# Expert layer over sorted rows: the first layer one tile ahead of the second, four weight buffers

**Profile.** One profiled execution on the slowest core, in us unless ns is written; L12 is line 12 of the kernel. 1 busy time (PEld: TensorE's weight loads), 2 busy tenths in 40 slices (PEclk: granted clock), 3 DMA queues, 4 the chain that ended last, 5 costly groups with the idle time before them and its releaser, 6 DMA issues. The chain is left out here.

```text
span 1753.1 us, 29376 instructions
## 1 busy us (share of the span) xinstructions
PE 1160.1 (66%) x8325; PEld 755.3 (43%) x8325; DVE 878.5 (50%) x2281; ACT 541.0 (31%) x1310; POOL 927.5 (53%) x830
## 2 busy tenths in 40 slices
PE   5379999998721118657147898988986660048886
PEld 4346666665211105445113454544443460037775
DVE  5746666665967962111145556565662470013432
ACT  2246666665100113212012222323221230024443
POOL 4844433331400467777659786776870227734443
PEclk9879999999655558878668999999998555579998
DMA  2120000000610003333342334343344473323221
GB/s 68 32 99 1 1 0 0 0 0 1 166 33 0 6 25 78 66 66 49 44 83 44 65 65 77 52 75 55 71 82 78 132 225 83 81 78 88 81 85 31
DMA packets 172486, 103.79 MB, mean 59 GB/s; under 512 B 104262, under 2 KB 165074, under 8 KB 171281
## 3 DMA queue, kind: packets, MB, share of 16 engines
q1 hardware_dynamic: 148578, 81.67, 20.6%
q0 software_dynamic: 22016, 21.10, 6.1%
q10 hardware_dynamic: 1839, 0.36, 0.1%
HBM read 53.95 MB, written 50.21 MB: 59 GB/s over the span
## 5 line engine op out<-in xcount | busy, mean ns | idle before, releaser
L1828 POOL TENSOR_TENSOR oa_prod_pool<-oa_q,oa_k 128x1680 f32<-128x1680 f32 (+7 forms) x128 | 297.5, 2358 | 17.1 <-PE oa_p_sc L1902 7.9
L665 ACT ACTIVATE at_probs<-at_p_s,at_neg_top 125x125 f32<-125x125 f32 x512 | 145.8, 373 | 116.7 <-DVE at_neg_top L739 116.6
L739 DVE TENSOR_REDUCE at_neg_top<-at_p_s 125x4 f32<-125x500 f32 x128 | 86.8, 678 | 114.8 <-PE at_p_s L541 114.0
L2652 POOL DMA_INDIRECT out_dram<-tp_result,tp_token x80 | 81.5, 1019 | 118.1 <-DVE tp_result L2745 105.9
L541 PE MATMUL at_p_s<-at_k_heads,at_q 128*125 128x500 f32 x256 | 134.0, 604 | 3.3 <-POOL at_k_heads L474 3.3
L2169 DVE TENSOR_TENSOR oa_prod_dve<-oa_p_q,oa_k 128x1728 f32<-128x1728 f32 (+1 forms) x64 | 126.7, 2002 | 12.9 <-ACT oa_k L2075 8.5
L1438 POOL DMA_INDIRECT h_rows<-ec_y,ec_rows_out x64 | 100.9, 1576 | 24.3 <-issue 23.2
L1931 PE MATMUL oa_p_zk<-oa_dense,oa_v_ones 125*32 125x125 f32 x1024 | 91.9, 529 | 30.3 <-DMA oa_dense<-diagonals 30.3
L2713 ACT ACTIVATE tp_hidden<-tp_p_hidden,tp_now 128x256 f32<-128x256 f32 x160 | 70.9, 475 | 99.0 <-PE tp_p_hidden L2677 98.9
L550 PEld LDWEIGHTS at_p_st<-ident,at_probs 125*125 125x125 f32 x512 | 75.6, 188 | 59.0 <-issue 58.3
L2425 POOL DMA_INDIRECT slot_rows<-di_rows,di_slot x64 | 76.3, 1192 | 43.8 <-issue 43.8
(11 more groups left out here) (343 smaller groups left out, 2665.0 us busy)
## 6 DMA issues: line engine op xcount, KB each, us to landing
slot_rows<-di_empty SPq DMA_DIRECT2D x1, 10320.0 KB, 38.5
tp_rows<-slot_rows SPq DMA_DIRECT2D x40, 258.0 KB, 2.7
diagonals<-oa_probs SPq DMA_DIRECT2D x16, 515.6 KB
oa_dense<-diagonals SPq DMA_DIRECT2D x16, 500.0 KB
oa_dense<-diagonals SPq DMA_DIRECT2D x16, 372.0 KB
experts<-in_m_pack_dram SPq DMA_DIRECT2D x1, 4112.0 KB, 46.2
ec_w<-in_e_w_dram SPq DMA_DIRECT2D x16, 256.0 KB, 3.4
diagonals<-at_zeros SPq DMA_DIRECT2D x2, 1953.1 KB
```

The source lines that it names most:

```text
L665: last = act.activation(probs[half][:, j, :], p_s[half][0:L, j * L:(j + 1) * L], ACT.Exp, bias=neg_top[:, b, h:h + 1], scale=-1.0)
L739: dve.tensor_reduce(neg_top[:, b, half * HALF:(half + 1) * HALF], p_s[half][0:L, 0:HALF * L].rearrange("n (h m) -> n h m", h=HALF), AX_X, ...
L1828: last = pool.tensor_tensor(prod_pool[SLOT[u]][:, a:e, :, lo:L], query_window(q_sb[p], e - a, lo), key_window(p, e - a, first, lo), ALU.mult)
L2652: pool.indirect_dma_start(out=T.out_rows, out_offset=bass.IndirectOffsetOnAxis(ap=token[a][:, s:s + 1], axis=0), in_=result[a][:, s, :], i ...
```

**Starting point.**

- time, median of 3 runs: 1750.73 us (1750.25 to 1752.45)
- the profiled execution: 1754.83 us, span 1753.1 us
- PE / PEld busy: 1160.1 us (66%) / 755.3 us (43%)
- DVE / ACT / POOL busy: 878.5 / 541.0 / 927.5 us
- this stage, first and last work of PE: from 1554.37 us to 1739.80 us of the span
- L2686 second layer, x640: 81.0 us busy, 280 ns each, idle before it 23.8 us, ended by ACT tp_hidden L2713
- L2677 first layer, x320: 77.3 us busy, 385 ns each, idle before it 0.6 us
- L2713 bias and ReLU on ACT, x160: 70.9 us busy, 475 ns each
- L2729 copy of the weights on DVE, x40: 27.9 us busy, 697 ns each
- L2652 scatter on POOL, x80: 81.5 us busy, 1019 ns each

**Reference program.**

```python
def _L1_ffn_ref(x, Wg, bg, W1, b1, W2, b2):
    # B, S, D, H, E = (4, 256, 128, 512, 8); here 64 x 125 = 8000 rows of 128
    xf = x.reshape(-1, d)
    scores = jax.nn.softmax(xf @ Wg + bg, axis=-1)
    top_s, top_i = jax.lax.top_k(scores, 1)
    idx, sc = top_i[:, 0], top_s[:, 0]
    out = jnp.zeros_like(xf)
    for e in range(n_experts):
        h = jax.nn.relu(xf @ W1[e] + b1[e]) @ W2[e] + b2[e]
        out = jnp.where((idx == e)[:, None], h, out)
    out = out * sc[:, None]
    return out.reshape(b, s, d)
# h = h + _L1_ffn_ref(_layernorm(h, axis=-1), ...)
```

**Modification.** TensorE now runs, for tile i: first layer of i, transposes of i+1, second layer of i-1. ScalarE copies the transposed rows of i+1 after the ReLUs of i. There are four buffers `now`, and VectorE copies the weights three tiles ahead. The last four tiles are taken out of the loops of TensorE and ScalarE.

```diff
--- before.py
+++ after.py
@@ -2599,7 +2599,7 @@
             return ctx.enter_context(nc.psum_tensor(name, shape, dt))
 
         experts, b2 = T.experts, T.expert_b2
-        now = [sb(f"tp_now{p}", [128, PACK]) for p in range(2)]
+        now = [sb(f"tp_now{a}", [128, PACK]) for a in range(4)]
         rows = [sb(f"tp_rows{a}", [128, S, ROW]) for a in range(4)]
         xT = [sb(f"tp_xT{p}", [D, TILE]) for p in range(2)]
         hidden = [sb(f"tp_hidden{p}", [128, FC, TILE]) for p in range(2)]
@@ -2674,59 +2674,75 @@
                 for c in range(FC):
                     if at_least(i, 1):
                         T.wait_alone(pe, relu_done, FC * (i - 1) + c + 1)
-                    pe.matmul(p_hidden[c][:, 0:TILE], now[p][:, W1 + c * 128:W1 + (c + 1) * 128], xT[p][:],
+                    pe.matmul(p_hidden[c][:, 0:TILE], now[a][:, W1 + c * 128:W1 + (c + 1) * 128], xT[p][:],
                               start=True, stop=True).then_inc(hidden_made, 1)
 
-            def out_of_hidden(i, p):
+            def out_of_hidden(i, a):
+                p = a % 2
                 T.wait_alone(pe, relu_done, FC * (i + 1))
                 if at_least(i, 2):
                     T.wait_alone(pe, b2_added, i - 1)
                 for s in range(S):
                     for c in range(FC):
                         last = pe.matmul(p_y[p][:, s, :], hidden[p][:, c, s * 128:(s + 1) * 128],
-                                         now[p][:, W2 + c * D:W2 + (c + 1) * D], start=(c == 0), stop=(c == FC - 1))
+                                         now[a][:, W2 + c * D:W2 + (c + 1) * D], start=(c == 0), stop=(c == FC - 1))
                 last.then_inc(y_made, 1)
 
             def tile(w, a):
-                transposes(w, a)
-                if at_least(4 * w + a, 1):
-                    out_of_hidden(4 * w + a - 1, (a + 1) % 2)
+                i = 4 * w + a
                 into_hidden(w, a)
-
+                if below(i, NTILES - 1):
+                    transposes(w + (a + 1) // 4, (a + 1) % 4)
+                if at_least(i, 1):
+                    out_of_hidden(i - 1, (a - 1) % 4)
+
+            transposes(0, 0)
             for a in range(4):
                 tile(0, a)
-            with pe.Fori(1, NTILES // 4) as w:
+            with pe.Fori(1, NTILES // 4 - 1) as w:
                 for a in range(4):
                     tile(w, a)
-            out_of_hidden(NTILES - 1, 1)
+            for a in range(4):
+                tile(NTILES // 4 - 1, a)
+            out_of_hidden(NTILES - 1, 3)
 
         @block.scalar
         def _(act):
-            def tile(w, a):
+            def keep_xT(w, a):
                 i, p = 4 * w + a, a % 2
                 T.wait_alone(act, xT_made, i + 1)
                 if at_least(i, 2):
+                    T.wait_alone(act, hidden_made, FC * (i - 1))
+                act.copy(xT[p][:], p_xT[p][:, 0:TILE]).then_inc(xT_kept, 1)
+
+            def tile(w, a):
+                i, p = 4 * w + a, a % 2
+                if at_least(i, 2):
                     T.wait_alone(act, y_made, i - 1)
-                act.copy(xT[p][:], p_xT[p][:, 0:TILE]).then_inc(xT_kept, 1)
                 for c in range(FC):
                     act.wait_ge(hidden_made, FC * i + c + 1)
                     act.activation(hidden[p][:, c, :], p_hidden[c][:, 0:TILE], ACT.Relu,
-                                   bias=now[p][:, B1 + c:B1 + c + 1]).then_inc(relu_done, 1)
-
+                                   bias=now[a][:, B1 + c:B1 + c + 1]).then_inc(relu_done, 1)
+                if below(i, NTILES - 1):
+                    keep_xT(w + (a + 1) // 4, (a + 1) % 4)
+
+            keep_xT(0, 0)
             for a in range(4):
                 tile(0, a)
-            with act.Fori(1, NTILES // 4) as w:
+            with act.Fori(1, NTILES // 4 - 1) as w:
                 for a in range(4):
                     tile(w, a)
+            for a in range(4):
+                tile(NTILES // 4 - 1, a)
 
         @block.vector
         def _(dve):
-            def bring(i, p):
-
-                if at_least(i, 2):
-                    T.wait_alone(dve, y_made, i - 1)
+            def bring(i, a):
+
+                if at_least(i, 4):
+                    T.wait_alone(dve, y_made, i - 3)
                 e = dve.value_load(T.tile_expert[0:1, bass.ds(i, 1)], min_val=0, max_val=E - 1)
-                dve.tensor_copy(now[p][:], experts[:, bass.ds(e, 1), :].rearrange("k o n -> k (o n)")
+                dve.tensor_copy(now[a][:], experts[:, bass.ds(e, 1), :].rearrange("k o n -> k (o n)")
                                 ).then_inc(now_done, 1)
 
             def finish(i, a, w):
@@ -2747,18 +2763,18 @@
                                                     in1=rows[a][:, s, D:2 * D], op0=ALU.mult, op1=ALU.add)
                 last.then_inc(result_done, 1)
 
-            bring(0, 0)
-            for i in range(1, 5):
-                bring(i, i % 2)
-                finish(i - 1, i - 1, 0)
-
+            for i in range(3):
+                bring(i, i)
+            for i in range(4):
+                bring(i + 3, (i + 3) % 4)
+                finish(i, i, 0)
             with dve.Fori(1, NTILES // 4 - 1) as w:
                 for a in range(4):
-                    bring(4 * w + a + 1, (a + 1) % 2)
+                    bring(4 * w + a + 3, (a + 3) % 4)
                     finish(4 * w + a, a, w)
             for a in range(4):
-                if a < 3:
-                    bring(NTILES - 3 + a, (a + 1) % 2)
+                if a == 0:
+                    bring(NTILES - 1, 3)
                 finish(NTILES - 4 + a, a, NTILES // 4 - 1)
```

**After the run.** The kernel now needs 1.1% less time.

The changed kernel took 1730.98 us (median of 4 runs, 1730.34 to 1731.70) against 1751.08 us (median of 4 runs of the kernel before): a ratio of 0.9885, 95% interval 0.9867 to 0.9902. It is 20.1 us faster, inside the range that was forecast (1722 to 1736), and 3 us above the point of 1728.

A forecast was written before the change was run, and what follows sets the result against it. TensorE was taken to set the pace of the last stage, the expert layer; 38 tiles x 0.6 us saved = 23 us, less half a microsecond at the start, gave 1728 us, range 1722 to 1736 us.

The forecast's parts named there:

- waiting for the last ReLU of the tile just multiplied: Expert layer, before each second layer: TensorE idles 0.59 us per tile; the next tile's first layer would cover it.
- the four weight buffers: Weight copies in the expert layer: four buffers let VectorE copy three tiles ahead; the work of every engine stays the same.
- The sum per tile: TensorE in the expert layer: 1.85 + 1.73 + about 0.3 us, 3.9 us with some sequencer time, against 4.55 to 4.6.
- a gain of 0.6 us a tile: Expert layer: saving per tile, over 38 tiles 38 x 0.6 = 23 us.
- the slack of the row buffer: Row reload in the expert layer: chain about 5.1 us against 5.6 us of TensorE work, half a microsecond to spare.
- TensorE's work in between: Before the transposes needing reloaded rows: two first layers, a second layer and a transpose, 1.73 + 0.3 + 1.85 + 1.73 = 5.6 us.
- The loss at the start: Start of the expert layer: the second tile's first layer must wait for its xT, costing half a microsecond.
- The danger named in the prediction: Row loads land in 5 us instead of 2.6, 9.9 us per tile pair, kernel about 1763 us; slower by over 0.2%: 0.03.

**Why the prediction was right, and where its terms were off.**

**What bounded the stage, and the cause of the gain.** The prediction held that TensorE set the pace and lost 0.59 us in every tile waiting for the last ReLU of the tile just multiplied, and that the first layer of the next tile would cover that wait. This is the main cause of the 20 us: TensorE's idle time before the second layer fell from 23.8 to 0.4 us, the tiles of the loop went from 4.585 to 4.00 us, and the stage from 185.4 to 163.1 us, while the four weight buffers alone, with TensorE and ScalarE in the old order, left kernel (ratio 0.9996, interval 0.9984 to 1.0009) and stage (185.4 us) as they were.

**What the four weight buffers are for.** The prediction said that they let the copies run ahead, and gave them no gain of their own. That is right, but they are needed: the new order with two buffers took 1952.93 us in its one run. The first layer of the next tile can't start there before the second layer two tiles back has ended and VectorE has copied new weights over those it used, 4 us later, and with those waits TensorE's granted clock was 0.71 over 40 us of the stage, against 1.00 in the changed kernel.

**The sum per tile.** Forecast were 1.85 + 1.73 + 0.3 us of work for a tile, 3.9 us. The work measures 1.79 + 1.73 + 0.22 = 3.73 us (each rounded), as the tiles outside the loop show, and all tiles once eight row buffers are there. The kernel as changed takes 4.00 us. The prediction multiplied by a gain of 0.6 us a tile, and the loop gave 0.585; that this came so close is in part luck. The new order by itself is worth 0.85 us a tile (4.585 to 3.73), more than the wait of 0.59, since groups with no wait between them also overlap (the second layer starts 0.22 us after the transposes, where these alone took 0.38, and the first layer 1.79 us after the second, not 1.85); and the row buffers, put at next to nothing, took 0.27 of it back. Two errors nearly cancelled.

**The step that failed: the slack of the row buffer.** A row buffer is loaded again once the result of its tile is done, and the transposes four tiles on need the new rows. The prediction saw this risk, put the chain from the end of a second layer to the landed rows at 5.1 us, against 5.6 us that TensorE has work before those transposes, and concluded that it fits but for a few tiles. In the loop it doesn't fit, for about every second tile. Counted from the start of a second layer in the trace of the kernel after:

| | us |
|---|---|
| second layer, start to end | 2.02 |
| to VectorE's start | 1.03 |
| to the finished result | 1.37 |
| to SyncE's issue of the load | 0.18 |
| to landing | 2.7 |
| to the transposes | about 0.3 |
| sum | 7.6 |

With all rows there TensorE reaches those transposes after 7.25 us (1617.17 to 1624.42 with eight row buffers). So they come 0.37 us late, and the second layer follows them by 0.40 instead of 0.22 us: 0.55 us for two tiles, 8.02 against 7.47. (That the second layer's waits are no longer worked off ahead when TensorE has just waited for rows would explain the 0.40; outside the loops the second layer started 0.28 us after transposes that were later still, but no run tests it by itself.) The prediction left out the step from landing to transposes (0.3), took 0.9 for the 1.03 us and 2.6 for the 2.7, put TensorE's work in between some 0.14 us too long, and set a chain counted from the modelled end of a matmul group (2.02 us) against a slack that began 0.17 us earlier, at the start of the next group (1.85 us).

That the ring of row buffers holds the tiles up, two kernels show that differ in nothing else: both unrolled by eight tiles, with four row buffers 1729.82 us and 3.80 and 4.14 us a tile in turn, with eight 1721.52 us and 3.73 us. The ring took back some 8 to 9 us of the 28 that the new order could give in the loop (33 x (4.585 - 3.73)).

By the same trace it does so only together with a chain that is longer inside the loops of TensorE and VectorE, where each wait is against a register and is followed by an increment. In the last eight tiles of the kernel unrolled by eight with four row buffers, which lie outside those loops, second layers start 3.73 to 3.74 us apart once one slow load is over: a second layer and the finishing behind it take 3.86 us there and 4.42 in the loop, and from landing to the weight load of the transposes it took 0.04 us and not 0.3. So the loop's form costs nothing in TensorE's own pace (3.73 us a tile in the loop with eight row buffers), but some 0.8 us in this chain, more than the 0.37 us by which it was too long; which part of that form does it stays open. The prediction read most of the chain's steps from tiles inside the loop and still came out 0.5 us short of the 5.6 measured from the end of the second layer to the transposes.

**Start and tail.** The loss at the start is there as said: TensorE stands still for 0.51 us before the second tile's first layer, which starts 0.1 us after its transposed rows are copied. Not foreseen was the tail, 1.1 us longer (14.4 against 13.3 us), as four scatters queue on GpSimd behind two second layers run back to back.

The Trainium skill (Perfetto Trace Analysis, Optimization Strategy) says that a gap which repeats on the engine that should be saturated can mean too few buffers for the next tile. It applies to what remained after the change; the trace agrees, as the gaps went when the row buffers were doubled.

**What to carry to other kernels.**

When a reordering shortens the period of a pipeline, or moves the first reader of a buffer ahead of other work, count each buffer ring again: the chain from the last reader through the refill to the first reader must fit in the new distance between them, measured start to start on the bottleneck engine, with the steps from one engine to the next in it. A slack of half a microsecond was used up here by steps left out or rounded down. Read the chain from the code as it will run: inside the loops here it was some 0.8 us longer than in the tiles unrolled outside them. And a wait put down to "issue" in front of an operation that reads freshly loaded data can be a late load: add up the chain before blaming the sequencer.

**What the runs showed of the hardware.**

- A wait against a register with an increment behind it cost TensorE nothing when its condition was long met (3.73 us a tile inside and outside the loop with eight row buffers). In a chain that others wait for, the loop's form showed: 4.42 us from the start of a second layer to its finished result inside the loops, 3.86 outside; 0.3 us from a late landing to the weight load that needs it inside, 0.04 outside. Behind a late load in the loop, the second layer came 0.40 us after the transposes instead of 0.22.
- With waits of about 4 us in each tile, between bursts of some 6.5 us of work, the granted clock was 0.71 over 40 us, and the first layer took 3.75 us for its eight records instead of 1.89. The loss was 199 us (1952.93 against 1753.91), twice the 100 that had been expected of waits alone, at full clock.
- Denser traffic hardly lengthened the loads: 2.6 us median at 87 GB/s before, 2.7 us at 95 to 98 GB/s after, with single ones up to 3.6 us, and one of 4.5 us in the kernel unrolled by eight with four row buffers. The danger named in the prediction, loads of 5 us throughout, did not come.
